# Sixteen of thirty-two field-pair units per chunk turned around, with their row sums spread over three engines

### Which function is being tuned?

```python
e = jnp.stack([tbl_0[ids[:, 0]], ..., tbl_31[ids[:, 31]]], axis=1)   # 512 x 32 x 64
p, q = e[:, ids_x, :], e[:, ids_y, :]              # the 496 pairs of fields
z = einsum('bpj,bpj->bp', einsum('bpi,pij->bpj', p, L0_rec_w), q)
h = concatenate([z, dense_ctx], axis=1)            # 496 + 16 = 512 columns
h = maximum(h @ W_top1 + b_top1, 0)                # 512 x 512
h = maximum(h @ W_top2 + b_top2, 0)                # 512 x 256
y = h @ W_top3                                     # 512 x 1
```

### What was edited?

Eight more units per chunk are turned, so 16 are summed (`NA`) and 16 turned (`NT`). The summed rows fill two blocks of 128 (`ZA`) and the turned ones two. Row sums are given out by `row_summer`: 21 units to VectorE, after the steps that `BY_VECTOR` names, 11 units of the last chunk to GpSimd (five halving adds and one last add, each waiting for the one ahead), the other 32 to ScalarE, four steps late in its order (`ROWS_LATE`). The fields' groups of the second chunk have four pairs where they had two; transposes come four, three, nine and nine steps ahead; the first layer goes through `pt` in two halves (`"l1a"`, `"l1b"`); sums come three steps late where they came two.

```diff
-TURNED = [3, 6, 9, 12, 16, 20, 23, 26]
+TURNED = [2, 3, 4, 6, 9, 10, 11, 12, 15, 16, 19, 20, 21, 23, 24, 28]
-ZA = 3
+ZA = 2
-BY_VECTOR = [(), (), (), (7,)]
+BY_VECTOR = [{0: 3, 4: 10, 5: 10, 7: 14, 10: 19, 12: 25, 13: 29}, {2: 6, 4: 9, 6: 12, 7: 17, 10: 19, 12: 22}, {1: 6, 4: 9, 5: 11, 8: 16, 10: 20, 12: 23, 14: 27}, {0: 4}]
+BY_POOL = (2, 3, 4, 6, 7, 8, 9, 10, 11, 12, 15)
...
+def row_summer(b):
+    if b // NT == BCH - 1 and b % NT in BY_POOL:
+        return "pool"
+    return "dve" if b % NT in BY_VECTOR[b // NT] else "act"
...
+ROWS_LATE = 4
...
-GROUPS = [(0, k, 1) for k in range(KP)] + [(1, k, 2) for k in range(0, KP, 2)]
-GROUPS += [(c, k, 4) for c in range(2, BCH) for k in range(0, KP, 4)]
+XN = [1, 4, 4, 4]
+GROUPS = [(0, k, 1) for k in range(KP)] + [(c, k, XN[c]) for c in range(1, BCH) for k in range(0, KP, XN[c])]
...
-AHEAD = [1, 3, 4, 4]
-MLP_AT = {"z": 8, "l1": 12, "l2": 16, "l3": 19}
+AHEAD = [4, 3, 9, 9]
+MLP_AT = {'z': 4, 'l1a': 7, 'l1b': 12, 'l2': 17, 'l3': 24}
...
-SUMS = {min(NS, step_a(SB * i + SB - 1) + 2): i for i in range(BCH * NA // SB)}
+SUMS_LATE = 3
+SUMS = {min(NS, step_a(SB * i + SB - 1) + SUMS_LATE): i for i in range(BCH * NA // SB)}
...
+            for b in range(last * NT, BCH * NT):
+                if row_summer(b) == "pool":
+                    pool.wait_ge(mult_done, mults(step_b(b)))
+                    pool.wait_ge(zt_ready, last - 1)
+
+                    halves = rows_done(b - 1, "pool") * 5
+                    t = turned[:, b % RB, :, :]
+                    for i in range(5):
+                        n = EMB >> i + 1
+                        if i:
+                            pool.wait_ge(halved, halves + i)
+                        nc.gpsimd.tensor_tensor(t[:, :, 0:n], t[:, :, 0:n], t[:, :, n:2 * n], ALU.add).then_inc(halved, 1)
+                    pool.wait_ge(halved, halves + 5)
+                    z = zB[:, last % 2, b % NT * 16:b % NT * 16 + 16]
+                    nc.gpsimd.tensor_tensor(z, t[:, :, 0], t[:, :, 1], ALU.add).then_inc(rows_pool, 1)
...
-            for t in range(-1, NS):
-                for user in TURNS[t]:
+            for t in range(-1, NS + ROWS_LATE):
+                for user in TURNS.get(t, ()):
                     through_pt(*user)
                 for b in range(BCH * NT):
-                    if step_b(b) == t - 1 and not by_dve(b):
+                    if step_b(b) == t - ROWS_LATE and row_summer(b) == "act":
                         row_sums(b)
...
-                    if step_b(b) == t - 1 and by_dve(b):
+                    if row_summer(b) == "dve" and t == b // NT * NU + BY_VECTOR[b // NT][b % NT]:
                         row_sums(b)
...
-                pe.wait_ge(rows_act, rows_done(c * NT + NT - 1, False))
-                pe.wait_ge(rows_dve, rows_done(c * NT + NT - 1, True))
+                pe.wait_ge(rows_act, rows_done(c * NT + NT - 1, "act"))
+                pe.wait_ge(rows_dve, rows_done(c * NT + NT - 1, "dve"))
+                if c == last:
+                    pe.wait_ge(rows_pool, rows_done(c * NT + NT - 1, "pool"))
```

More of the change, by code:

```diff
@@ L45 @@
 ZCH = 4
-ZA = 3
+ZA = 2
 ZU = NA // ZA
 Z_ORDER = [z for z in range(ZCH) if z != ZA - 1] + [ZA - 1]
-assert NU == 32 and NT == 8 and all(UNITS[u][0] == "four" for u in TURNED)
+assert NU == 32 and NT == 16 and all(UNITS[u][0] == "four" for u in TURNED)
 assert ZCH * P == FIELDS * (FIELDS - 1) // 2 + DENSE
-BY_VECTOR = [(), (), (), (7,)]
+BY_VECTOR = [{0: 3, 4: 10, 5: 10, 7: 14, 10: 19, 12: 25, 13: 29}, {2: 6, 4: 9, 6: 12, 7: 17, 10: 19, 12: 22}, {1: 6, 4: 9, 5: 11, 8: 16, 10: 20, 12: 23, 14: 27}, {0: 4}]
+BY_POOL = (2, 3, 4, 6, 7, 8, 9, 10, 11, 12, 15)
 def step_a(a):
@@ L62, in step_b, with rows_done @@
     return b // NT * NU + TURNED[b % NT]
[L65 to L71, removed]
+def row_summer(b):
+    if b // NT == BCH - 1 and b % NT in BY_POOL:
+        return "pool"
+    return "dve" if b % NT in BY_VECTOR[b // NT] else "act"
+def rows_done(b, engine):
+    return sum(row_summer(v) == engine for v in range(b + 1))
 def slot_of(u, bank, slot):
@@ L111, in first @@
     return c * NU + next(u for u in range(NU) if any(k in slot_of(u, b, s)[:2] for b in range(2) for s in range(4)))
-GROUPS = [(0, k, 1) for k in range(KP)] + [(1, k, 2) for k in range(0, KP, 2)]
-GROUPS += [(c, k, 4) for c in range(2, BCH) for k in range(0, KP, 4)]
+XN = [1, 4, 4, 4]
+GROUPS = [(0, k, 1) for k in range(KP)] + [(c, k, XN[c]) for c in range(1, BCH) for k in range(0, KP, XN[c])]
 NG = len(GROUPS)
-AHEAD = [1, 3, 4, 4]
-MLP_AT = {"z": 8, "l1": 12, "l2": 16, "l3": 19}
+AHEAD = [4, 3, 9, 9]
+MLP_AT = {'z': 4, 'l1a': 7, 'l1b': 12, 'l2': 17, 'l3': 24}
 USERS = [(max(-1, first(c, k) - AHEAD[c]), "x", g) for g, (c, k, _) in enumerate(GROUPS)]
-USERS += [((c + 1) * NU + at, what, c) for c in range(BCH) for what, at in MLP_AT.items()]
+USERS += [((c + 1) * NU + at, what, c) for c in range(BCH) for what, at in MLP_AT.items()
+          if c < BCH - 1 or what != "l1b"]
 USERS.sort(key=lambda v: (min(v[0], NS), v[1] != "x", v[0], v[2]))
@@ L261, in copy_z, with layer1 @@
                 nc.scalar.copy(zT[:, ZA:ZCH, cols(c)], pt[:, 0:ZCH - ZA, :]).then_inc(pt_read, 1)
-            def layer1(c):
-                act.wait_ge(h1_ready, c + 1)
+            def layer1(c, half):
+                act.wait_ge(h1_ready, 2 * c + half + 1)
                 act.wait_ge(s_mlp, 16 * 5)
@@ L268, in layer1 @@
                     act.wait_ge(h2_ready, c)
-                for n in range(N1):
-                    if not by_vector(c, n, N1):
-                        i = nc.scalar.activation(h1[:, n, :], l1_out(c, n), ACT.Relu, bias=b1s[:, n:n + 1])
+                for n in range(2 * half, 2 * half + 2):
+                    i = nc.scalar.activation(h1[:, n, :], l1_out(c, n), ACT.Relu, bias=b1s[:, n:n + 1])
                 i.then_inc(pt_read, 1)
@@ L291, in through_pt @@
                     copy_z(v)
-                elif what == "l1":
-                    layer1(v)
+                elif what == "l1a":
+                    layer1(v, 0)
+                elif what == "l1b":
+                    layer1(v, 1)
                 elif what == "l2":
@@ L454, in sums, with layer1 @@
                 mm.then_inc(sum_done, 1)
-            def layer1(c, zs):
-                for n in range(N1):
+            def layer1(c, ns, zs):
+                for n in ns:
                     for z in zs:
                         i = nc.tensor.matmul(l1_out(c, n), w1s[:, z, n * P:(n + 1) * P], zT[:, z, cols(c)],
-                                             start=(z == 0), stop=(z == ZA - 1))
-                if z == ZA - 1:
-                    i.then_inc(h1_ready, 1)
+                                             start=(z == Z_ORDER[0]), stop=(z == Z_ORDER[-1]))
+                    if z == Z_ORDER[-1] and n % 2:
+                        i.then_inc(h1_ready, 1)
             def layer2(c):
@@ L469, in layer2 @@
                         else:
-                            pe.wait_ge(pt_read, PLACE["l1", c] + 1)
+                            pe.wait_ge(pt_read, PLACE["l1a" if i < 2 else "l1b", c] + 1)
                         mm = nc.tensor.matmul(l2_out(c, n), w2s[:, i, n * P:(n + 1) * P], h1[:, i, :],
@@ L488, in through_pt @@
                     transpose_z(v)
-                elif what == "l1":
-                    pt_free("l1", v)
+                elif what == "l1a":
+                    pt_free("l1a", v)
                     pe.wait_ge(s_mlp, 16 * 5)
                     pe.wait_ge(z_out, v + 1)
-                    layer1(v, Z_ORDER)
+                    layer1(v, (0, 1), Z_ORDER)
+                elif what == "l1b":
+                    pt_free("l1b", v)
+                    layer1(v, (2, 3), Z_ORDER)
                 elif what == "l2":
@@ L516, in _ @@
             pe.wait_ge(z_out, BCH)
-            pt_free("l1", last)
+            pt_free("l1a", last)
             pe.wait_ge(mult_done, mults(NS - 2))
-            layer1(last, Z_ORDER[:-1])
+            layer1(last, range(N1), Z_ORDER[:-1])
             sums_of(BCH * NA // SB - 1)
             pe.wait_ge(z_out, BCH + 1)
-            layer1(last, Z_ORDER[-1:])
+            layer1(last, range(N1), Z_ORDER[-1:])
             through_pt("l2", last)
```

12 lines of the change are left out of this document (8 added, 4 removed).

### Where does the old version spend its time?

The page is one execution under the profiler, slowest core; times in us unless marked ns, Lnnn a source line. Parts: engine busy times, 40 slices in busy tenths (PEclk is TensorE's granted clock), DMA queues, the critical chain, the costliest instruction groups (busy, mean ns, idle before and its releaser), DMA issues.

```text
span 248.4 us, 8768 instructions
## 1 busy us (share of the span) xinstructions
PE 218.0 (88%) x3476; PEld 177.4 (71%) x3476; DVE 156.5 (63%) x188; ACT 139.7 (56%) x1054; POOL 121.1 (49%) x132
## 2 busy tenths in 40 slices
PE   0158885889969997999999999999999999999994
PEld 0046563666748874988789788797898789878883
DVE  0024547478673787276797886649878883688921
ACT  2000629546970089656893397775950998549002
POOL 4777777777777777777777777710000000000000
PEclk9999999999997999999999999999999999999999
DMA  6776889811111111111111111100000000000000
GB/s 179 244 235 212 265 216 304 297 30 31 29 25 29 29 30 26 29 29 28 32 26 30 30 29 29 26 15 3 3 3 3 4 1 4 3 3 3 3 0 0
DMA packets 7593, 15.63 MB, mean 63 GB/s; under 512 B 2817, under 2 KB 3073, under 8 KB 7426
## 3 DMA queue, kind: packets, MB, share of 16 engines
q1 hardware_dynamic: 3458, 10.89, 13.3%
q0 software_dynamic: 4096, 4.20, 8.4%
HBM read 15.08 MB, written 0.00 MB: 61 GB/s over the span
## 4 chain that ended last, share of the span: by engine, by line
PE 80%; issue 5%; DVE 4%; ACT 4%; DMA 3%; POOL 2%; DVEq 0%
PE pu L435 36%; PE pz L452 17%; PE pu L427 12%; PE pt L459 5%; PE pt L404 5%; ACT turned L256 3%; PE pt L471 3%; DVE prod L345 2%; DMA emb<-in_tbl,idx 2%; POOL emb L237 2%; DVE turned L331 2%; PE pu L459 1%; PE pt L481 1%; DMA idx<-in_ids 1%; ACT eT L247 1%
## 5 line engine op out<-in xcount | busy, mean ns | idle before, releaser
L345 DVE TENSOR_TENSOR prod<-pu,eT 128x1024 f32<-128x1024 f32 (+3 forms) x128 | 111.9, 918 | 76.4 <-PE pu L435 76.1
L237 POOL DMA_INDIRECT emb<-in_tbl,idx x128 | 120.9, 945 | 41.1 <-issue 38.7
L256 ACT ACTIVATE turned<-turned 128x64 f32<-128x64 f32 x496 | 118.8, 245 | 14.9 <-DVE turned L331 14.3
L435 PEld LDWEIGHTS pu<-eT,ws 64*128 64x128 f32 x1536 | 96.1, 195 | 21.8 <-issue 17.8
L435 PE MATMUL pu<-eT,ws 64*128 64x128 f32 x1536 | 105.4, 286 | 6.4 <-issue 3.2
L256 ACT ACTIVATION_READ_ACCUMULATOR turned<-turned 128x1 f32 x496 | 94.6, 191 | 0.0
L452 PE MATMUL pz<-prod,select 128*32 128x128 f32 x1536 | 48.4, 280 | 0.0
L452 PEld LDWEIGHTS pz<-prod,select 128*32 128x32 f32 x1536 | 41.8, 112 | 8.1 <-DVE prod L345 4.7
L247 ACT COPY eT<-pt 128x128 f32<-128x128 f32 (+2 forms) x32 | 11.7, 366 | 59.5 <-PE pt L404 59.5
L331 DVE TENSOR_TENSOR turned<-pu,emb 128x1024 f32<-128x1024 f32 x32 | 38.9, 1217 | 4.6 <-PE pu L427 4.2
L427 PE MATMUL pu<-ws,eT 64*128 64x512 f32 x128 | 35.0, 623 | 3.0 <-issue 2.6
(11 more groups left out here) (22 smaller groups left out, 19.7 us busy)
## 6 DMA issues: line engine op xcount, KB each, us to landing
ws<-in_w SPq DMA_DIRECT2D x16, 512.0 KB, 4.4
emb<-in_tbl,idx POOLq DMA_INDIRECT x128, 2.5
w1s<-in_w SPq DMA_DIRECT2D x1, 1024.0 KB
zT<-in_dense SPq DMA_DIRECT2D x1, 768.0 KB, 8.2
w2s<-in_w SPq DMA_DIRECT2D x1, 512.0 KB
idx<-in_ids SPq DMA_DIRECT2D x1, 64.0 KB, 1.8
identity<-in_ident SPq DMA_DIRECT2D x1, 64.0 KB, 2.1
w3s<-in_w SPq DMA_DIRECT2D x1, 1.0 KB
```

Of the source, the lines that this page charges most:

```text
L237: nc.gpsimd.indirect_dma_start(out=emb[:, c, x, :], out_offset=None, in_=tables[x], in_offset=bass.IndirectOffsetOnAxis(ap=idx[:, c, x:x + ...
L256: i = nc.scalar.activation(t, t, ACT.Copy, accum_out=zB[:, b // NT % 2, b % NT * 16 + v:b % NT * 16 + v + 1])
L345: nc.vector.tensor_tensor(p[:, banks, slots, :], u[:, banks, slots, :], e, ALU.mult).then_inc(mult_done, 1)
L435: i = nc.tensor.matmul(pu[:, t % UR, bank, slot, :], ws[rows, u, slot, :], eT[rows, k, cols(c)], start=True, stop=True)
```

### How long did it take before?

| | |
|---|---|
| median of 3 runs | 250.46 us (250.19 to 252.77) |
| the profiled execution, its own time | 250.47 us |
| its span in the trace | 248.4 us |
| TensorE busy | 218.0 us, 88% of the span |
| VectorE busy | 156.5 us, 63% |
| ScalarE busy | 139.7 us, 56% |
| GpSimd busy | 121.1 us, 49%, all of it in the first two thirds |
| chain that ended last | TensorE 80%, waits without a shown cause 5%, VectorE 4%, ScalarE 4%, transfers 3% |

### What was expected?

TensorE was taken to bound chunks two to four, ScalarE to pace the first: 70.2 + 48.6 + 47.7 + 45.3 and a 13.0 tail give a 224.8 us span, with 2.07 around it 227, range 220 to 237.

### Faster or slower?

Run time went down by 8.0%.

The changed kernel takes 231.44 us (median of 10 runs, 230.13 to 231.96) against 251.46 us for the kernel before in the same rounds: a ratio of 0.920, with a 95% interval of 0.917 to 0.923, so 8.0% faster. Forecast were 227 us and 9.4%, in a range of 220 to 237. The profiled execution took 232.09 us, with a span of 230.3 where 224.8 were forecast.

A forecast was written before the change was run, and what follows sets the result against it.

The forecast's parts named there:

- Later chunks: Chunks two to four: TensorE bounds them, fewer sums save 4.1 us each; lengths 48.6, 47.7 and 45.3 us.
- turned neighbours: Turned units that follow each other, nine per chunk: between nothing and 0.1 us each, taken as nothing.
- The two waits of 0.5 us: TensorE waits 0.5 us at the second chunk's second layer and 0.5 at its row-sum transposes in the third chunk.
- 0.78 for a group of transposes: Fourth chunk: one group of four transposes fewer, since these come earlier, saving 0.78 us.
- First chunk: ScalarE's row sums and copies set the pace; first product at 21.0 us, second chunk starts at 70.2 instead of 79.7.
- The wait for pair 11: First chunk: TensorE waits 2.3 us for pair 11's copy, which stands behind three units' row sums on ScalarE.
- the half clock behind it: First chunk, after the wait for pair 11: half the granted clock, counted as 1.5 us, between 0 and 1.5.
- the prediction's cause: First chunk: ScalarE's row sums and copies set the pace, with second chunk's start at 70.2 us.
- GpSimd's unit: Last chunk: six adds per unit, 2.0 to 3.83 us, taken as 2.6; hidden up to 3.2 us a unit.
- the rival of a late GpSimd: TensorE waits 4.6 us for the last chunk's row sums: 232 to 233 us; chance 0.22.
- The split: Whole kernel: 16 us gained from the sums, some 9 from the first chunk, the rest small.

The follow-up runs named there:

- the new frame alone: Changed kernel with the old eight turned units and no GpSimd row sums, keeping new transpose leads, row-sum lateness and top-layer places: 238.35 us (0.949).
- the sums without the frame: Changed kernel's sixteen turned units and row-sum split, with the old leads, row-sum lateness, second-chunk groups and top-layer places: 261.35 us (1.042).

### Why the prediction came out as it did

- **Later chunks.** Right: 4 us a chunk, turned neighbours at no price, VectorE and ScalarE fit. The two waits of 0.5 us that were stepped through did not come (TensorE is idle for 0 and 0.16 us in the second and third chunk). The second is therefore 0.45 shorter; that the third agrees to 0.2 is luck, as its work is 47.69 us for 47.2. The fourth is 0.7 long. The forecast had credited it with 0.78 for a group of transposes that moves to an earlier chunk; the new frame alone moves that group as well, and its fourth chunk is no shorter (50.2 for 50.2).
- **First chunk.** The end was right (71.1 for 70.2), and so was the first product (21.0). The reason was not. VectorE was checked in the second, third and fourth chunk but not in the first, where it has seven reductions and no idle time from 30.3 to 69.5 us. The wait for pair 11 and the half clock behind it did not come, because VectorE was late already; that the sizes of the two causes agree is luck. Once VectorE was relieved, both came (1.93 and 1.5 us), so the prediction's cause is real but second in line.
- **The failed step: GpSimd's unit.** 2.6 taken, 3.60 measured. The lower end was built from VectorE's adds, and the taken value lay close to it on the ground that it was the same instruction. Hand-over was no problem: 3.60 less the 3.25 of the six adds leaves 0.35, under the 0.6 allowed. The adds themselves are 1.87 times VectorE's at 512 elements (1275 ns for 683), 1.78 at 256 and 1.57 at 128. What stood behind it in the working held: 19.3 + 8 x 3.6 - 45.3 = 2.8, for a measured wait of 2.74. The rule cited from the Trainium skill (GPSIMD Engine Reference, 3.1: half of VectorE's rate) was nearer with its estimate of 3.9, and this trace agrees with it for the larger adds.
- **The clock behind that wait.** Neither the forecast nor the rival of a late GpSimd had the 1.6 us that the first layer loses at the lower level, though the earlier trace rows show the same after a wait of 2.07 us. It is what makes the tail 14.4 for 13.0.
- **The sum.** 0.9 (first chunk), -0.5, 0.2 and 0.7 (the later ones), 2.8 (the wait) and 1.4 (the tail) are the 5.5 us between 224.8 and 230.3. The rival of a late GpSimd (232 to 233) is what happened, at three fifths of its wait and with the clock added. The time is inside the range, but not in the 222 to 229 that had a chance of 0.55.
- **The split** into 16 and 9 was wrong as a sum of independent parts. The frame is worth 13.1 with the old units, the sums 6.9 on top of it (12.1 with one GpSimd unit fewer), and the sums without the frame cost 10 us.

### What carries over to other kernels?

Work moved onto an engine that the trace hasn't shown at it should be priced by the upper bound until a run shows it, and sized so that its last piece is ready with a unit to spare: here one unit of 3.6 us decided 5 us. Check every engine in every stage, the one that isn't being looked at too; two engines that hide behind each other show little or nothing (1.06 and 0 of 4.12 us here) when one alone is relieved. And before the gain of less work is added to that of a better order, ask whether the first exists without the second.

### What did the runs show of the hardware?

GpSimd's dependent adds lie close to a line of 2.1 ns per element and 0.19 us each (1275, 738, 458, 322, 242 and 216 ns for 512 to 16 elements in a partition). The other surprise is the clock. Five profiled executions had nearly the same wait ahead of the last transposes, 2.69, 2.70, 2.73, 2.74 and 2.75 us; the 18 products of the first layer behind it then took 2.17, 4.00, 2.81, 3.80 and 2.17 us. The same idle time cost between nothing and 2.5 us (in the second and the third, six products ahead of them also took 1.62 for 0.91), so part of the differences of 1 to 2 us between these kernels is that. By the mean granted clock all twelve runs of the kernel after lost it, and two of the four with pairs two steps ahead did not. Why the clock falls in one execution and not in another, these runs don't tell.
